# The first channel group of left and right copied into the triangle's buffer, and layer 2's kept in SBUF

## What was changed

Each layer gets one area of 64 KB a partition, `shared`. It holds the triangle's four blocks (left and right, two halves each). During the projection of layers 0, 1 and 3 its second half serves as one of the two staging buffers, and four further DMAs for every eight chunks copy the first channel group from the staging buffer into the first half, SBUF to SBUF; the stores to DRAM leave that group out. The block of the projection no longer waits for the stores of the second staging buffer; the triangle's SyncE does, before its first load, which is that of the second group. In layer 2 both groups fit, ScalarE writes them in place, and there are no stores or loads. The output stage's rings lie in the same area. In layers 0 and 3 the weights to be folded lie in it too until the first copy. The access patterns of the mask's multiplication on GpSimd and of the product on VectorE have one dimension less for the same elements.

```diff
@@ -151,6 +152,13 @@
 def layer(nc, n, kind, a, x, x_new, c, k, ps):
+    low, HG = (BF16, 16) if kind == "masked_bf16" else (F32, 8)
+    with nc.sbuf_tensor(f"shared{n}", [P, SHARED], F32) as shared:
+        blocks = shared[:].bitcast(low).rearrange(f"p ({'l n' if kind == 'plain' else 'n l'} b s e) -> p l n b s e", l=2, n=2, b=2, s=S // SEG)
+        layer_stages(nc, n, kind, a, x, x_new, shared, blocks, c, k, ps)
+
+
+def layer_stages(nc, n, kind, a, x, x_new, shared, blocks, c, k, ps):
     normed_in = kind != "plain"
     masked = kind in ("masked", "masked_bf16")
     low = BF16 if kind == "masked_bf16" else F32
...
@@ -406,16 +416,23 @@
 SEG_PARTS = 8
-def store_part(sp, left_right, stage, seg, HG, part, done):
+def store_part(sp, left_right, stage, seg, part, done):
     lr, kb, g = part // 4, part // 2 % 2, part % 2
     groups = left_right[lr].rearrange("n k b s e -> k n b s e")
-    src = stage[:, g, kb, lr, :, :]
-    dst = groups[:, :, kb, bass.ds(seg + g * (S // SEG // 2), 1), :].rearrange("k n s e -> k n (s e)")
+    src = stage[:, g, kb, lr, 1:, :]
+    dst = groups[:, 1:, kb, bass.ds(seg + g * (S // SEG // 2), 1), :].rearrange("k n s e -> k n (s e)")
     sp.dma_start(dst, src).then_inc(done.sem, 16)
-def project(nc, n, kind, low, HG, x, a, left_right, c, k, ps):
+def store_first(sp, blocks, stage, seg, lr, g, done):
+
+    src = stage[:, g, :, lr, 0, :]
+    dst = blocks[:, lr, 0, :, bass.ds(seg + g * (S // SEG // 2), 1), :].rearrange("p b s e -> p b (s e)")
+    sp.dma_start(dst, src).then_inc(done.sem, 16)
+
+
+def project(nc, n, kind, low, HG, x, a, left_right, blocks, c, k, ps):
...
@@ -437,14 +454,22 @@
         xn, hi, lo = sb("xn", [P, 2, CH]), sb("hi", [P, 8, CH], F16), sb("lo", [P, 8, CH], F16)
         sig, gates = sb("sig", [P, 4, CH]), sb("gates", [P, 4, CH])
         paired = low == BF16
-        stage = sb("stage", [P, 2, 2, 2, 2, C // HG, SEG * HG], low)
+        stage0 = sb("stage0", [P, 2, 2, 2, C // HG, SEG * HG], low)
+        second = blocks[:, 0, 1] if paired else blocks[:, :, 1].rearrange("p l b s e -> p (l b) s e")
+        stage = [stage0[:], second.rearrange("p b s e -> p (b s e)").rearrange("p (g b l n e) -> p g b l n e", g=2, b=2, l=2, n=C // HG)]
         Z, VAR, R, GATE = ps[0][:, 0, :], ps[0][0:2 * BATCH, 1, :], ps[1][:, 0, :], ps[1][:, 1, :]
         PAIR = [ps[2], ps[3]]
         AHEAD_Z = [Z, GATE]
         pair_read = c["pair_read"] if masked else c["lr_done"]
-        fold = Fold(nc, ctx, n, kind, a, c, {**k, "spread_in": xn[:].rearrange("p a b -> p (a b)")}, ps)
+        scratch = {}
+        if not paired:
+            free = blocks[:, 0, 0].rearrange("p b s e -> p (b s e)")
+            scratch = {"w_raw": free[:, 0:640], "w_scaled": free[:, 640:1280], "b_rows": free[0:2, 1280:1920]}
+            if masked:
+                scratch["mask_in"] = free[:, 1920:1920 + 2 * S].rearrange("p (b i) -> p b i", b=2)
+        fold = Fold(nc, ctx, n, kind, a, c, {**k, "spread_in": xn[:].rearrange("p a b -> p (a b)")}, ps, scratch)
         block = ctx.enter_context(nc.Block())
         bodies = NCH // BODY
...
@@ -490,8 +515,11 @@
                     if q % SCH == 0:
                         sp.wait_ge(c["lr_done"].sem, c["lr_done"]((i * BODY + q) * 2))
+                        for lr in range(2):
+                            for g in range(2):
+                                store_first(sp, blocks, stage[seg % 2], i * 2 + seg, lr, g, c[f"first_out{seg % 2}"])
                     for part in (q % SCH * 2, q % SCH * 2 + 1):
-                        store_part(sp, left_right, stage[:, seg % 2], i * 2 + seg, HG, part, c[f"lr_out{seg % 2}"])
+                        store_part(sp, left_right, stage[seg % 2], i * 2 + seg, part, c[f"lr_out{seg % 2}"])
             def step(i, q, more, first=False):
                 if q % 2 == 0 and more(LOAD):
...
@@ -517,7 +545,8 @@
             for s in range(2):
                 sp.wait_ge(c[f"gate_out{s}"].sem, c[f"gate_out{s}"](16 * NCH // 4))
             for s in range(2):
-                sp.wait_ge(c[f"lr_out{s}"].sem, c[f"lr_out{s}"](16 * SEG_PARTS * bodies))
+                sp.wait_ge(c[f"first_out{s}"].sem, c[f"first_out{s}"](64 * bodies))
+            sp.wait_ge(c["lr_out0"].sem, c["lr_out0"](16 * SEG_PARTS * bodies))
         @block.tensor
         def _(pe):
...
@@ -705,11 +734,12 @@
                 if q % SCH == 0 and not masked:
                     dve.wait_ge(c[f"lr_out{b}"].sem, c[f"lr_out{b}"](i * 16 * SEG_PARTS))
+                    dve.wait_ge(c[f"first_out{b}"].sem, c[f"first_out{b}"](i * 64))
                 for row in range(ROWS):
-                    factor = sig[:, (2 * q + row) % 4, :].rearrange("p (c n h) -> p c n h", c=4, h=HG)
+                    factor = sig[:, (2 * q + row) % 4, :].rearrange("p (c e) -> p c e", c=4)
                     dst = factor if masked else staged(b, q, row)
                     dve.wait_ge(c["sig_done"].sem, c["sig_done"](m * 2 + row + 1))
-                    dve.scalar_tensor_tensor(dst, pair(row, 1).rearrange("p c (n h) -> p c n h", h=HG),
+                    dve.scalar_tensor_tensor(dst, pair(row, 1),
                                              k["largest"][:, 1:2], factor, ALU.mult, ALU.mult).then_inc(pair_read.sem, 1)
             def step(i, q, more):
...
@@ -737,11 +767,12 @@
                     if q % SCH == 0 and row == 0:
                         pool.wait_ge(c[f"lr_out{b}"].sem, c[f"lr_out{b}"](i * 16 * SEG_PARTS))
+                        pool.wait_ge(c[f"first_out{b}"].sem, c[f"first_out{b}"](i * 64))
                     pool.wait_ge(c["pair_read"].sem, c["pair_read"](m * 2 + row + 1))
-                    product = sig[:, (2 * q + row) % 4, :].rearrange("p (a n h) -> p a n h", a=4, h=HG)
+                    product = sig[:, (2 * q + row) % 4, :].rearrange("p (a e) -> p a e", a=4)
                     by_g = k["mask"][:].rearrange("p g b i -> p (g b) i")
-                    mk = by_g[:, :, bass.ds(m * ROWS + row, 1)].unsqueeze(3).to_broadcast([P, 4, P // HG, HG])
+                    mk = by_g[:, :, bass.ds(m * ROWS + row, 1)].to_broadcast([P, 4, P])
                     pool.tensor_tensor(staged(b, q, row), product, mk,
                                        ALU.mult).then_inc(c["lr_done"].sem, 1)
...
@@ -807,12 +839,6 @@
                 m = i * BODY + q
                 sp.wait_ge(c["gate_done"].sem, c["gate_done"](m + 1))
                 sp.dma_start(gate[:, bass.ds(m * CH, CH)], gates[:, q % 4, :]).then_inc(c[f"gate_out{q % 4}"].sem, 16)
-                if q % SCH == SCH - 1:
-
-                    sp.wait_ge(c["lr_done"].sem, c["lr_done"](m + 1))
-                    b = q // SCH
-                    for part in range(SEG_PARTS):
-                        store_part(sp, left_right, stage[:, b], i * 2 + b, HG, part, c[f"lr_out{b}"])
             for q in range(6):
                 load(0, q)
...
@@ -883,13 +906,12 @@
                 for q in range(BODY):
                     m = i * BODY + q
                     b = q // SCH
-                    if q % SCH == 0:
-                        act.wait_ge(c[f"lr_out{b}"].sem, c[f"lr_out{b}"](i * 128))
                     act.wait_ge(c["sig_done"].sem, c["sig_done"](m + 1))
                     for row in range(ROWS):
                         at = q % SCH * ROWS + row
                         for kb in range(2):
-                            dst = stage[:, b, :, kb].rearrange("p g l n (h i) -> p g (l n) h i", h=HG)[:, :, :, :, at]
+                            segs = blocks[:].rearrange("p l n b (g s) (h i) -> p b s g (l n) h i", g=2, h=HG)[:, kb, bass.ds(i * 2 + b, 1)]
+                            dst = segs[:, :, :, :, :, at].rearrange("p a g m h -> p (a g) m h")
                             last = act.activation(dst, product[:, q % 2, 2 * row + kb, :].rearrange("p (g n h) -> p g n h", g=2, h=HG),
                                                   ACT.Sigmoid)
                     last.then_inc(c["lr_done"].sem, 1)
...
@@ -919,8 +939,8 @@
     rounded_first = low == BF16
     RING = 2 if turned else 4
     with ExitStack() as ctx:
-        left = ctx.enter_context(nc.sbuf_tensor(f"left{n}", [P, 2, 2, S // SEG, HG * SEG], low))
-        right = ctx.enter_context(nc.sbuf_tensor(f"right{n}", [P, 2, 2, S // SEG, HG * SEG], low))
+        left, right = blocks[:, 0], blocks[:, 1]
+        stays = turns == 1
         packed = ctx.enter_context(nc.sbuf_tensor(f"packed{n}", [P, RING, 2, S], low))
         rounded = ctx.enter_context(nc.sbuf_tensor(f"rounded{n}", [P, 4, 2 * S], BF16)) if rounded_first else None
         right_t = ctx.enter_context(nc.sbuf_tensor(f"right_t{n}", [P, 2, 2, S], F32)) if turned else None
...
@@ -939,16 +959,25 @@
         def o_of(ch):
             return O[:].rearrange("p b i g h -> p b g i h")[:, :, :, :, bass.ds(ch, 1)].rearrange("p b g i h -> p b g (i h)")
-        @block.sync
-        def _(sp):
-            with sp.Fori(0, turns) as t:
-                for s in range(2):
-
```

(74 more changed lines are left out.)

## The program it belongs to

```python
# layer 0, after xn = layernorm(groupnorm(x)); layer 1 the same, left and right in bf16
left = xn @ Wl.T * m * sigmoid(xn @ Wlg.T)
right = xn @ Wr.T * m * sigmoid(xn @ Wrg.T)
out = einsum('bikd,bjkd->bijd', left, right)
out = layernorm(out) * sigmoid(xn @ Wog.T) @ Wout.T
# layer 2, 16 channels, no layernorm of x
a = sigmoid((x @ Wa1 + ba1) * (x @ Wa2 + ba2))      # b likewise
z = einsum('bikc,bkjc->bijc', a, b)
out = sigmoid(x @ Wg + bg) * (_ln(z) @ Wz + bz)
# layer 3, 64 channels, left = a, right = b, contracted as in layer 2
# each layer: x = x + out
```

## Where the time went without the edit

| | |
|---|---|
| time, median of 3 runs | 2241.92 us (2240.76 to 2245.84) |
| the profiled execution | 2241.74 us, span 2239.9 us, mean granted clock 0.948 |
| TensorE busy | 1814.5 us, 81% |
| VectorE / ScalarE / GpSimd busy | 1521.0 / 1309.4 / 807.1 us |
| DMA queue q1 | 541.01 MB, 70.1% of 16 engines' span |
| HBM | 314.43 MB read, 226.49 MB written |
| stores of left/right, issue to landing | x128 in the page's count, 6.4 us |
| loads of left / right, issue to landing | x22 each in the page's count, 7.8 / 12.2 us |

### Its profile

How to read it: one execution, slowest core, us unless ns; L and a number is a source line. 1 busy time by engine, 2 the same in 40 slices (tenths; PEclk the granted TensorE clock), 3 DMA queues, 4 the chain that set the end, 5 groups by cost and what they waited for, 6 DMA issues and landing times. The chain is left out here.

```text
span 2239.9 us, 40644 instructions
## 1 busy us (share of the span) xinstructions
PE 1814.5 (81%) x10389; PEld 966.6 (43%) x10389; DVE 1521.0 (68%) x3171; ACT 1309.4 (58%) x2413; POOL 807.1 (36%) x740
## 2 busy tenths in 40 slices
PE   0999994897998999955699786777799998499766
PEld 0333442784542344333355464633233434388432
DVE  7588885226745999966875575488488889244675
ACT  0577773466995777744599464333377776144322
POOL 0144444006960444444798000088100000000699
PEclk9999998898999999988899899899899999699999
DMA  7368677775993454547499698399547767655699
GB/s 318 111 189 256 207 240 231 283 293 199 366 335 117 154 183 159 169 142 300 155 366 361 216 305 287 158 365 399 200 127 231 238 212 224 237 230 220 210 352 338
DMA packets 353472, 542.22 MB, mean 242 GB/s; under 512 B 23627, under 2 KB 205518, under 8 KB 345686
## 3 DMA queue, kind: packets, MB, share of 16 engines
q1 hardware_dynamic: 353366, 541.01, 70.1%
HBM read 314.43 MB, written 226.49 MB: 241 GB/s over the span
## 5 line engine op out<-in xcount | busy, mean ns | idle before, releaser
L1263 POOL TENSOR_TENSOR out_scaled<-O,out_rs 128x128 f32<-128x128 f32 (+1 forms) x128 | 97.9, 767 | 739.0 <-DVE out_rs L1170 737.8
L562 PE MATMUL ps<-w_heads,hi 64*128 64x256 f16 x3072 | 292.1, 273 | 29.0 <-DVE sig L712 20.1
L1059 ACT ACTIVATE O<-ps 128x512 f32 (+1 forms) x144 | 151.8, 1054 | 233.4 <-PE ps L979 233.4
L625 ACT ACTIVATE sig<-ps,largest 128x512 f32<-128x512 f32 x384 | 246.5, 691 | 51.4 <-PE ps L562 49.9
L606 ACT ACTIVATE zs<-ps,shift 128x512 f32<-128x512 f32 x192 | 131.7, 686 | 213.3 <-PE ps L530 209.7
L1307 PE MATMUL ps<-ident,out_scaled 128*128 128x128 f32 (+1 forms) x1024 | 163.8, 285 | 107.6 <-POOL out_scaled L1263 107.5
L1307 PEld LDWEIGHTS ps<-ident,out_scaled 128*128 128x128 f32 (+1 forms) x1024 | 114.7, 134 | 278.1 <-POOL out_scaled L1263 193.7
L562 PEld LDWEIGHTS ps<-w_heads,hi 64*128 64x128 f16 x3072 | 154.3, 95 | 181.3 <-issue 65.9
L1004 DVE COPY packed<-right 128x512 f32<-128x512 f32 (+1 forms) x208 | 96.9, 490 | 190.4 <-DMA right<-left_right 141.0
L745 POOL TENSOR_TENSOR stage<-sig,mask 128x512 f32<-128x512 f32 x128 | 133.4, 1076 | 236.2 <-DVE sig L712 236.2
L979 PE MATMUL ps<-left,packed 128*128 128x256 f32 (+1 forms) x768 | 154.7, 355 | 77.8 <-DVE packed L1004 77.0
(11 more groups left out here) (136 smaller groups left out, 3645.2 us busy)
## 6 DMA issues: line engine op xcount, KB each, us to landing
left_right<-stage SPq DMA_DIRECT2D x128, 512.0 KB, 6.4
out_gs<-gate SPq DMA_DIRECT2D x256, 256.0 KB, 4.5
gate<-gates SPq DMA_DIRECT2D x96, 512.0 KB, 2.9
x_dram<-out_xo SPq DMA_DIRECT2D x192, 256.0 KB, 4.3
out_xs<-x_dram SPq DMA_DIRECT2D x192, 256.0 KB, 4.6
left<-left_right SPq DMA_DIRECT2D x22, 2048.0 KB, 7.8
right<-left_right SPq DMA_DIRECT2D x22, 2048.0 KB, 12.2
xs<-x_dram SPq DMA_DIRECT2D x64, 512.0 KB, 4.1
```

The source lines that it names most:

```text
L562: last = pe.matmul(PAIR[row][:, g, kb * S:kb * S + S], tokens[half, q % 8, at:at + P], k["w_heads"][half, part, :], start=(step == 0), sto ...
L625: act.activation(sig[:, slot, :].rearrange("p (c e) -> p c e", c=4), pair(row, 0), ACT.Sigmoid, scale=k["largest"][:, 0:1]).then_inc(c["si ...
L1059: act.activation(o_of(ch), ps[h % 4 // 2][:, h % 2, :].rearrange("p (b g i) -> p b g i", b=2, g=2), ACT.Copy).then_inc(c["o_copied"].sem, 1)
```

## Expected

The prediction took transfers at four projection-to-triangle joints and inside layer 2's projection to bound the kernel. Gains of 44 us (joints of layers 0, 1, 3), 18 and 20 sum to 82; 2241.9 less 82 gives 2160 us, range 2135 to 2190.

## On the chip

The edit saved 3.6% of the run time.

The kernel takes 2160.2 us (median of 4 runs, 2158.62 to 2162.93) against 2241.34 us before: 0.9643 of it, 95% interval 0.963 to 0.9655, 81 us less. The profiled execution has a span of 2159.6 us, 80.3 us under that of before.

What follows compares the result with a forecast made beforehand.

Steps and rivals of the forecast that it cites:

- Layer 0, forecast 13 us as the work of one group: Joint from layer 0's projection to its triangle: gains one group's work, eight channels at 1.63 us each, 13 us.
- The first packing: Layer 0's joint: the triangle starts at about 385 us, not 400, with SyncE still issuing the last stores before the barrier.
- The second group's data: Layer 0's joint: its load waits for the last store to land, so it arrives at about 400 us.
- Layers 1 and 3, forecast 13 and 18 us: Their joints: each gains one group's work, 13 us by estimate in layer 1, 18 us in layer 3 at 2.26 a channel.
- Layer 2's joint, forecast 18 us: Between layer 2's projection and triangle: no store or load, so TensorE's pause of 15 and some 6 us shrinks, saving 18.
- TensorE's pause: At layer 2's joint: 15 us plus some 6 us beside it was to shrink to about 3 us.
- Layer 2's projection, forecast 20 us: Chunks move 512 KB instead of 640 KB, from 2.03 to about 1.75 us each; 56 chunks save some 20 us.
- Nothing is paid on the path.: 32 further copies a layer replace the same bytes in the stores; GpSimd and VectorE forms keep their elements; no cost.
- The other side, 2255 us by slower masked projections: Small copies and GpSimd's new pattern slow each masked projection by 8% or so of some 300 us; slower: chance 0.03.

## Looking back

### Why the prediction was right, and which of its reasons was not

The main cause, outright: at three joints between projection and triangle the first contraction no longer waits for a 4 MB load behind the last stores, and layer 2 moves none of its left and right through DRAM. With the first group stored and loaded again in layers 0, 1 and 3 the kernel took 2207.9 us against 2160.2, so those joints are 47.7 us of the 81 (44.5 by the two traces); the rest, some 34 us, is layer 2's.

The forecast of 2160 us, the terms' order of size and the two causes came out. That it hit within a microsecond is luck in part: several terms were off by 1 to 2 us and cancelled.

- **Layer 0, forecast 13 us as the work of one group.** Its joint, from the end of the projection to the first packing, went from 29.9 to 13.9 us and its projection ended 2.0 us later, so its triangle began 14.0 us sooner. The first packing was forecast for about 385 us and came at 386.0, once SyncE had issued its last store at 385.0. The second group's data was forecast for about 400 us and VectorE had it at 402.5. A group's work is 13.8 us and not 13: ScalarE copies the contracted channels 1.73 us apart, where the count of matmul instructions in a window had given 1.63. The copies keep that distance from the first group to the second (403.36 and 405.08 us), so TensorE did not wait for the second group, though VectorE, which packs ahead, waited 5.7 us.
- **Layers 1 and 3, forecast 13 and 18 us.** Their joints shrank by 14.0 and 16.9 us. The prediction's reason, that the second group's landing is the limit and the gain therefore one group's work, does not hold in the changed kernel: in layer 3 a group's work is 18.0 us and the gain was 16.9, what the start moved. With the wait for the last stores put back ahead of the barrier, and nothing else, the joints of layers 0 and 3 grew from 13.9 to 18.2 us and the kernel took 2171.2 us: the start counts, in layer 0 too, where 3.2 of the 4.3 us came out at the end of the triangle. With the last stores issued after the barrier the first group of layer 0 started 8.8 us sooner, the wait for the second grew from 5.7 to 17.2 us, and the kernel took 2166.7 us: a still earlier start counts for nothing. The changed kernel stands where the two limits meet within about a microsecond, which is why a sum by either came out close.
- **Layer 2's joint, forecast 18 us.** 22.3 to 5.5 us, 16.8 less. TensorE's pause was put at 3 us and is 5.
- **Layer 2's projection, forecast 20 us.** 133.6 to 115.2 us, 18.4 less: 1.80 us a chunk where 1.75 was said. The forecast's own figures, 2.03 us down to 1.75 for 56 chunks, make 16 us and not 20; the chunks with stores had taken about 2.14 us (an estimate, 133.6 us less eight chunks at 1.70, over 56), so two errors met. That the stores' traffic was the reason came out: with the stores put back and nobody waiting for them the projection spanned 135.3 us, and with the same bytes in a quarter of the DMAs still 131.3. Whether it is the bytes, their 512-byte pieces or SyncE's longer issuing (78.3 and 75.2 us in these two, 46.3 without stores) is open.
- **"Nothing is paid on the path."** Small, but wrong. At a joint SyncE now issues four copies and then eight smaller stores, in layer 0 12.9 us together where the eight stores alone took 11.7, in layer 1 7.6 against 6.0, in layer 3 12.9 against 12.3. So 0.6 to 1.6 us a joint is paid on the path, as the barrier waits for SyncE. Layer 0's projection may pay too: it ended at 370.5 to 372.1 us in the five traces with the copies and at 369.6 and 370.1 in the two without; as kernels with the same code there differ by 1.6 us, that isn't settled.
- **The other side, 2255 us by slower masked projections.** It did not come: the two masks of GpSimd take 2.06 us in both kernels, and the kernel that keeps the new area and access patterns but loads the first group again has joints of 29.9, 22.5 and 30.9 us against 29.9, 22.3 and 30.8.

The Trainium skill (DMA: Bandwidth & Descriptors, Anatomy of one DMA) says that "any semaphore wait happens on the issuing sequencer before dispatch". The trace agrees: in layer 0 the load of the second group is issued at 389.56 us, 4.5 us after SyncE's last store issue ended, when that store has landed (389.54).

The same page of the Trainium skill (Bandwidth) asks for DMAs of 1 MiB or more. Neither size here reaches that; going from 128 KB to 512 KB changed layer 2's projection by 4 of 20 us.

### What to carry to other kernels

Where data goes out to DRAM and comes straight back behind a barrier, follow three times at the joint: when the last store is issued, when it lands, and when the next stage has enough to start. Keeping only the first piece on chip takes one load off that chain, and the gain ends where the second piece's landing meets the end of the first piece's work, so pushing the start further brings nothing. In a stage where the DMA engines are busy nearly all the time (a share of 0.96 here), stores that leave the queue can come back as time even if nobody waited for them: 18 of 134 us here. And an engine's wait for data is a loss only where the engine behind it runs out of work: VectorE still waits 5.7 us at each group of layer 0, and TensorE doesn't.

### What the runs showed of the hardware

- SyncE can be held while it issues: eight stores of 512 KB in 512-byte pieces took it 11.65 us and eight of 448 KB 10.15 us, while two loads of 2 MB took 0.83 us once those stores had landed. Behind two such stores of 512 KB in layer 2 the issue of a 256 KB load took 1.86 us instead of 0.34, so what is already queued counts. A barrier behind such stores waits for the issuing as well as for the landing.
- Stores in pieces of 512 bytes moved 280 GB/s at a DMA share of 1.0 (before, 371 to 386 us), the long loads behind them 429 to 433 GB/s. The Trainium skill (DMA: Bandwidth & Descriptors, Where 436 GB/s comes from) puts the ceiling at 435.2 GB/s, and the loads agree. The Specifications of the same page of the Trainium skill name 512 bytes as the least transfer for line rate; the stores here, at exactly that size, stayed about a third below, and the measurement decides. These stores and the loads differ in direction as well as in the length of their pieces, and no run separates the two.
- A pause of TensorE costs again after it ends. After 14 us without work (372 to 386 us, layer 0 of the changed kernel) it ran its next 5 us at a granted clock of 0.50, the level of 1.2 GHz. Where the last stores were issued after the barrier, TensorE started sooner, had a clock of 1.00 from 385 to 392 us, worked 1.8 us of the 12 from 392 to 404, and ran the next 5 us at 0.50 again, with 10 matmul instructions instead of the 25 of the 5 us after.
